# The second layer's first operands start 12 steps sooner and at another pace; the first batch's roots move from GpSimd to the Vector engine

## The chip, the cores and the metric

One core of one Trainium2 chip runs the whole program. The metric is the device time of one execution in microseconds (us), measured three times; the median counts. The engines are TensorE (PE; PEld is its weight load), the Vector engine (DVE), the Scalar engine (ACT), GpSimd (POOL) and SyncE (SP), which here only issues DMAs. Each engine takes its instructions strictly in the order in which the program was written for it, and waits where a semaphore tells it to.

## The reference: two layers of attention and feed-forward

```python
x = x + ga0 * attn0(norm(x)); x = x + gb0 * ffn0(norm(x))     # first layer
x = x + ga1 * attn1(norm(x)); x = x + gb1 * ffn1(norm(x))     # second layer
# attn1, for each batch of 8, 512 rows, 16 heads:
def exterior(p1, p2):                      # six "Pluecker" coordinates of a line
    L = p1[..., PI] * p2[..., PJ] - p1[..., PJ] * p2[..., PI]
    n = clip(norm(L, axis=-1), 1e-12)
    return L / n
write_lines = exterior(w1, w2); read_lines = exterior(r1, r2)
logits = q @ k.T * scale + (read_lines @ J @ write_lines.T) * decay_weights * bias_scale
```

ffn0 quantises its inputs to FP4 in blocks of 16 (a chain of nine DVE operations and one on GpSimd for each piece). x is 8 batches of 512 rows by 128 channels in float32.

## The kernel before

**Stages.** The first layer's attention (`attention0`) and feed-forward (`ffn0`) run in one interleaved stage; behind a barrier (`gate`, L74 and L81) the second layer's attention runs head by head. What each batch's heads need (scaled q, k, v and the lines; `operands_pe`, `operands_dve`, `operands_act`, `operands_pool` in `attention1`) is made beside other work. The operands of batch 0, and the first eleven steps of batch 1, are made ahead, in the tail of the first stage. They are what this change moves.

**Steps.** The order is written out by hand. Attention0 is a loop over 48 blocks `u` (32 blocks of 128 query rows, and 16 empty ones in which only the rest goes on). Beside it a common counter of steps, `f` from 0 to 215, advances 4.5 steps per block. In step `f` each engine first issues ffn0's work of that step and then `slot_<engine>(f)`. ffn0 has a period of 18 steps per batch; the last step of batch b's feed-forward on DVE, `2Y` at L913, is at step 85+18b: batches 4 to 7 at steps 157, 175, 193, 211. These four instructions serve below as mile posts (they start at 237.19, 264.13, 303.71 and 322.67 us).

**The ahead slots.** `operands_slot(f, behind)` says which operand step falls in step f. There are 27 of them (I number them k = 0 to 26). Before, they begin at FREE = 159 and fill two of every three steps, the other engines one step behind PE: on DVE k is at step 160 + 3(k//2) + k%2. From k = 16 on, batch 1's steps 0 to 10 are issued in the same slot. Of batch 0: k = 0, 1 statistics (DVE); 2 the scale of the norm (GpSimd); 3 normalised rows (ACT); 4 to 9 transposes and products (PE, ACT), with `std`, the split of q and k, on GpSimd at 6 and 7; 10 and 11 the products of the line coordinates `M` (GpSimd, L1404 and L1405); 12 their differences `L` and squares `sq` (GpSimd, L1412 to L1421); 13 the sum of squares and a bit-trick first guess of 1/sqrt (DVE, L1299 to L1303); 14 and 15 three Newton steps on `roots` and the product of `L` with them (GpSimd, L1426 to L1434); 16 and 18 transposes of `L` (PE, L1279), the copy `raw` (ACT, L1361 and L1364), decayed rows (DVE, L1312 to L1321); 19 and 20 the low halves (GpSimd, L1439 and L1440). SyncE then stores all this in DRAM and fetches it head by head.

**Buffers.** Attention0 uses buffers of the second layer: `roots` and `3xh` for its weights, `raw`, `L`, `sq` for its exponentials and outputs, and the `ring` for q, k, v. So `slot_*` waits in front of its first operand for attention0's last residual (`first.s_add`, GpSimd L591). The ring is cleared by ACT at steps 160 to 167 (`zero_act`, L1462) and filled by DMA afterwards.

## Time and profile before

| | |
|---|---|
| time, median of 3 runs | 1046.6 us (1043.72, 1048.62, 1046.6) |
| the profiled execution's own time | 1043.87 us |
| its span, first to last instruction | 1042.6 us |
| busy: PE, DVE, ACT, POOL | 867.4, 746.9, 657.5, 406.3 us |
| mean granted TensorE clock | 0.946 of full speed |
| first stage | to the barrier at 326.1 us |

The span is what the profile explains; 1.3 us of the execution lie outside it. All times in the rows are counted from the span's start. An engine's idle time matters only where that engine, or one that waits for it, sets the end of the stage.

### The profile page before, as it was taken

How to read it: one execution, taken by the hardware profiler on the slowest of the kernel's cores; microseconds unless marked ns; L12 is line 12 of the kernel's file. 1: busy time of each engine (PE TensorE's matmuls, PEld its weight loads, DVE VectorE, ACT ScalarE, POOL GpSimd, SP SyncE). 2: the span in 40 equal slices, each digit the busy share in tenths (PEclk: the TensorE clock that was granted, in tenths of full speed). 3: DMA queues.
4: the chain of work that ended last, by engine and by line, in shares of the span. 5: the costliest groups of instructions: out<-in, count | busy, mean ns of one | idle time of the engine just before them, and what ended most of it. 6: DMA issues, size and time to landing. Idle time of an engine off the chain costs nothing.

```text
span 1042.6 us, 25479 instructions
## 1 busy us (share of the span) xinstructions
PE 867.4 (83%) x9999; PEld 529.3 (51%) x9999; DVE 746.9 (72%) x1784; ACT 657.5 (63%) x1154; POOL 406.3 (39%) x664
## 2 busy tenths in 40 slices
PE   5688888876465798998989899898978868898987
PEld 2344455554343465665656566565555533444434
DVE  4776888898585778677786877868878547666554
ACT  4668888746133365756566575665656747685866
POOL 3043455456865544373553645444232210101000
PEclk8899999998766699999999999999999989999999
DMA  5000000000324262543425334261552000000000
GB/s 148 22 1 1 1 1 1 1 1 3 103 65 117 67 169 50 127 122 88 130 66 138 81 98 120 66 171 47 133 145 65 3 1 1 21 2 21 1 22 21
DMA packets 70698, 63.60 MB, mean 61 GB/s; under 512 B 30600, under 2 KB 62824, under 8 KB 70576
## 3 DMA queue, kind: packets, MB, share of 16 engines
q1 hardware_dynamic: 70064, 61.90, 22.1%
q8 instruction: 83, 1.36, 0.6%
q14 instruction: 39, 0.32, 0.1%
q10 hardware_dynamic: 512, 0.02, 0.0%
HBM read 34.02 MB, written 27.36 MB: 59 GB/s over the span
## 4 chain that ended last, share of the span: by engine, by line
PE 45%; DVE 11%; issue 6%; ACT 5%; POOL 2%; DVEq 0%; POOLq 0%; ACTq 0%
PE bank L2081 12%; PE bank L1662 7%; PE bank L1637 3%; PE bank L1610 3%; PE bank L1602 3%; PE bank L1618 3%; PE bank L1599 2%; PE bank L1592 2%; DVE bank L1745 1%; ACT 4g L2139 1%; PE bank L1628 1%; DVE 4f L2175 1%; PE bank L1670 1%; PE bank L1625 1%; DVE roots L1299 1%
## 5 line engine op out<-in xcount | busy, mean ns | idle before, releaser
L1823 ACT ACTIVATE ET<-bank 64x512 f32<-64x512 f32 x128 | 75.5, 590 | 102.3 <-PE bank L1628 101.5
L2162 DVE TENSOR_TENSOR act<-4f,act 128x512 f16<-128x512 f32 x96 | 66.4, 691 | 57.7 <-ACT act L2129 57.5
L1818 ACT ACTIVATE ET<-bank 128x768 f32<-128x768 f32 x128 | 103.2, 806 | 2.3
L1745 DVE TENSOR_TENSOR bank<-bank,W 128x256 f32<-128x256 f32 x128 | 54.7, 427 | 51.6 <-PE bank L1592 51.6
L1750 DVE TENSOR_TENSOR bank<-bank,WT 128x256 f32<-128x256 f32 x128 | 55.3, 432 | 49.9 <-PE bank L1618 49.9
L1755 DVE TENSOR_REDUCE mo<-bank 128x4 f32<-128x512 f32 x128 | 87.8, 686 | 2.7 <-PE bank L1602 2.5
L1662 PE MATMUL bank<-ET,vv 128*32 128x128 f32 (+2 forms) x1792 | 89.1, 323 | 0.8 <-DVE O L1780 0.8
L2129 ACT ACTIVATE act<-4f 128x512 f16<-128x512 f32 x96 | 60.4, 630 | 28.6 <-DVE 4f L2175 26.6
L1763 DVE TENSOR_REDUCE mo<-bank 128x3 f32<-128x384 f32 x128 | 70.0, 547 | 0.0
L1764 DVE TENSOR_REDUCE mo<-bank 128x3 f32<-128x384 f32 x128 | 70.0, 547 | 0.0
L1602 PE MATMUL bank<-maskq,identh 128*64 128x512 bf16 x256 | 62.7, 396 | 0.0
L2081 PE MATMUL bank<-act,std 128*128 128x512 f16 x256 | 57.9, 387 | 0.1
L1599 PE MATMUL bank<-ring 128*64 128x128 f16 x256 | 28.1, 236 | 34.8 <-DVE bank L1745 34.8
L2081 PE MATMUL bank<-act,cp 128*128 128x512 f16 x256 | 56.4, 379 | 0.0
L1662 PEld LDWEIGHTS bank<-ET,vv 128*32 128x32 f32 x1792 | 43.6, 109 | 23.8 <-issue 22.2
L1824 ACT ACTIVATE ET<-bank 64x256 f32<-64x256 f32 x128 | 48.6, 379 | 1.5
L2150 ACT ACTIVATE 4f<-bank,roots 128x512 f32<-128x512 f32 x64 | 43.3, 676 | 7.4 <-PE bank L2081 7.4
L1628 PE MATMUL bank<-maskk,identh 128*64 128x256 bf16 x256 | 47.3, 274 | 0.0
L1404 POOL TENSOR_TENSOR M<-cp 128x192 f32<-128x192 f32 (+2 forms) x48 | 23.8, 496 | 55.3 <-ACT cp L1355 55.3
L2199 POOL TENSOR_TENSOR X<-X,4Y 128x512 f32<-128x512 f32 x8 | 10.1, 1268 | 90.3 <-DVE 4Y L2188 90.3
L139 POOL TENSOR_TENSOR rstd<-ve,neghalf 128x4 f32<-128x4 f32 x8 | 9.3, 1164 | 92.2 <-DVE ve L121 92.2
L2081 PEld LDWEIGHTS bank<-act,std 128*128 128x128 f16 x256 | 25.5, 100 | 31.2 <-issue 3.5
(377 smaller groups left out, 2539.7 us busy)
## 6 DMA issues: line engine op xcount, KB each, us to landing
ring<-scr_q SPq DMA_DIRECT2D x16, 324.0 KB
QO<-scr_q SPq DMA_DIRECT2D x16, 324.0 KB
ring<-scr_a SPq DMA_DIRECT2D x16, 252.0 KB
KA<-scr_a SPq DMA_DIRECT2D x16, 252.0 KB
ring<-scr_k SPq DMA_DIRECT2D x16, 168.0 KB
KB<-scr_k SPq DMA_DIRECT2D x16, 168.0 KB
scr_a<-dk SPq DMA_DIRECT2D x8, 288.0 KB, 2.6
X<-in_x SPq DMA_DIRECT2D x8, 256.0 KB, 4.9
```

The source lines that it names most:

```text
L1602: m = pe.matmul(tiles(psD[z, :]), sh.identh[:, z], over(maskq, NT), start=False, stop=True, skip_group_check=True)
L1628: m = pe.matmul(half(psDT[z, :], 0), sh.identh[:, z], over(maskk, NT), start=False, stop=True, skip_group_check=True)
L1662: m = pe.matmul(psO[r:r + 32, c0:c1], vv[b % NV][:, v0:v0 + 32], ET[n % NE][:, e0:e0 + c1 - c0], start=c0 == 0, stop=k == NT - 1, skip_gro ...
L1745: dve.tensor_tensor(half(psD, 1), half(psD, 1), over(W[:, h * HB:(h + 1) * HB], NT), ALU.mult).then_inc(s_wq, 1)
L1755: dve.tensor_reduce(tiles(mo[g % 2][:, x * NT * NT:(x + 1) * NT * NT])[:, :, NT - 1], tiles(psD), AX.X, ALU.max).then_inc(s_ra, 1)
L1763: dve.tensor_reduce(to[:, 12:15], tiles(psX[:, 0:3 * P], 3), AX.X, ALU.max).then_inc(s_rb, 1)
L1764: dve.tensor_reduce(to[:, 6:11:2], tiles(psX[:, 512:512 + 3 * P], 3), AX.X, ALU.max).then_inc(s_rc, 1)
L1818: act.activation(ET[n % NE][:, T:SEG * P], psXT[:, 0:NP * P], ACT.Exp).then_inc(s_expo, 1)
L1823: act.activation(to[0:HB, :], psDT[0:HB, :], ACT.Exp)
L2081: m = pe.matmul(to, l, r, start=n == 0, stop=n == len(todo) - 1)
L2129: act.activation(act_[s][layer % 2][0][:, o * T:(o + 1) * T], f32_[f % 3], ACT.Copy).then_inc(s_hi, 1)
L2162: dve.tensor_tensor(lo, f32_[f % 3], hi, ALU.subtract).then_inc(s_lo, 1)
```

## The change

The slots begin at step 147 instead of 159 and fill every second step instead of two in three; GpSimd's slots move from one step behind PE to the same step as PE. On DVE, k is now at step 148 + 2k: k = 0 moves from 160 to 148, k = 13 from 179 to 174, k = 16 from 184 to 180, k = 20 from 190 to 188, and k = 26 from 199 to 200. The waits for attention0's last residual now stand in front of k = 12 on ACT and GpSimd; PE waits only for attention0's last v at k = 0. Attention0's output weights move from `3xh` to `dqn`, which is written later. For batch 0 the Newton steps and the product `L` times `roots` are issued on DVE, in k = 14 and 15; for the other batches they stay on GpSimd.

```diff
--- before.py
+++ after.py
@@ -614,7 +614,8 @@
     first = Thread()
     first.begin_act, first.begin_dve, first.scale_dve = begin_act, begin_dve, scale_dve
     first.s_x, first.s_rest, first.s_chans, first.s_rows = s_x, s_rest, s_chans, s_rows
-    first.pe, first.dve, first.act, first.pool, first.s_add, first.signals = on_pe, on_dve, on_act, on_pool, s_add, signals
+    first.pe, first.dve, first.act, first.pool, first.signals = on_pe, on_dve, on_act, on_pool, signals
+    first.s_v, first.s_proj, first.s_add = s_v, s_proj, s_add
     return first
@@ -950,13 +951,14 @@
     second = ffn0(c, t, sh, ahead, first)
     rest = second.rest
-    FREE = 159
+    BEGIN, FREE = 147, 159
+    LINES = 12
     def operands_slot(f, behind):
-        q, r = divmod(f - FREE - behind, 3)
-        n = 2 * q + r - ahead.slots
-        return n if r < 2 and -ahead.slots <= n < 0 else None
+        q, r = divmod(f - BEGIN - behind, 2)
+        return q - ahead.slots if r == 0 and 0 <= q < ahead.slots else None
     def beside(thread, slot, rest=iter(())):
         f = count()
@@ -969,22 +971,21 @@
     def slot_pe(f):
         n = operands_slot(f, 0)
         if n == -ahead.slots:
-            pe.wait_ge(first.s_add, B)
+            pe.wait_ge(first.s_v, B)
         if n is not None:
             ahead.pe(n)
     def slot_dve(f):
         n = operands_slot(f, 1)
+        if n in (-ahead.slots, H - ahead.slots):
+            dve.wait_ge(second.s_add, (n + ahead.slots) // H + 1)
         if n is not None:
-            b, begun = divmod(n + ahead.slots, H)
-            if begun == 0:
-                dve.wait_ge(first.s_add, B)
-                dve.wait_ge(second.s_add, b + 1)
             ahead.dve(n)
     def slot_act(f):
         n = operands_slot(f, 1)
-        if n == -ahead.slots:
+        if n == LINES - ahead.slots:
             act.wait_ge(first.s_add, B)
         if FREE < f <= FREE + 8:
@@ -993,8 +994,9 @@
             ahead.act(n)
     def slot_pool(f):
-        n = operands_slot(f, 1)
-        if n == -ahead.slots:
+        n = operands_slot(f, 0)
+        if n == LINES - ahead.slots:
             pool.wait_ge(first.s_add, B)
         if n is not None:
             ahead.pool(n)
@@ -1104,7 +1106,7 @@
     units = dk_[0:3, 0:G * KX // 2]
-    first_weights = roots, xh[:, 0:D], c.sb("bq", 2, at=held), s_w0
+    first_weights = roots, dqn_.bitcast(F32)[:, 0:D], c.sb("bq", 2, at=held), s_w0
     first_room = raw_.bitcast(F32)[:, 0:T], raw_.bitcast(F32)[:, T:2 * T], L[:, 0:T], sq[:, 0:T]
     ONES = (8 + 2 * RING + 4) * 16
     power = M[:, 0:H * HB], cp[:, 0:H * HB]
@@ -1301,7 +1303,13 @@
         dve.tensor_scalar(n2, n2, 1e-24, None, ALU.max).then_inc(s_n2, 1)
         dve.wait_ge(s_n2, 2 * b + 2)
         dve.tensor_scalar(rn.bitcast(I32), n2.bitcast(I32), -0.5, float(0x5F3759DF), ALU.mult, ALU.add).then_inc(s_rn, 1)
-        yield from blank(3)
+        yield
+        if b == 0:
+            dve.wait_ge(s_rn, 1)
+            yield from newton(dve, b)
+        else:
+            yield
+        yield
         for j in range(2):
             ps, hi, lo = psA[0:NR, :], part(raw, 2 - 2 * j), part(raw, 3 - 2 * j)
             dve.wait_ge(s_raw, 2 * b + j + 1)
@@ -1370,6 +1378,22 @@
             act.activation(to, x, ACT.Copy)
             act.activation(part(near, 0, T // 2), x_near, ACT.Copy).then_inc(s_d16, 1)
             yield
+    def newton(eng, b):
+        for i in range(3):
+            for k, (x_, y_) in enumerate(((rn, rn), (nh, n2))):
+                eng.tensor_tensor(nh, x_, y_, ALU.mult).then_inc(s_newton, 1)
+                eng.wait_ge(s_newton, 12 * b + 4 * i + k + 1)
+            eng.tensor_scalar(nh, nh, -0.5, 1.5, ALU.mult, ALU.add).then_inc(s_newton, 1)
+            eng.wait_ge(s_newton, 12 * b + 4 * i + 3)
+            eng.tensor_tensor(rn, rn, nh, ALU.mult).then_inc(s_newton, 1)
+            eng.wait_ge(s_newton, 12 * b + 4 * i + 4)
+            if i == 1:
+                yield
+        Lv = L.rearrange("p (s i h) -> p s i h", s=8, i=NL)
+        eng.tensor_tensor(Lv, Lv, rn.rearrange("p (s o h) -> p s o h", s=8, o=1).to_broadcast([P, 8, NL, H]), ALU.mult).then_inc(s_Ln, 1)
     def operands_pool(b):
         yield from blank(2)
@@ -1420,18 +1444,11 @@
             pool.wait_ge(s_d16, 2 * b)
         pool.tensor_tensor(sq, L, L, ALU.mult).then_inc(s_sq, 1)
         yield from blank(2)
-        pool.wait_ge(s_rn, b + 1)
-        for i in range(3):
-            for k, (x_, y_) in enumerate(((rn, rn), (nh, n2))):
-                pool.tensor_tensor(nh, x_, y_, ALU.mult).then_inc(s_newton, 1)
-                pool.wait_ge(s_newton, 12 * b + 4 * i + k + 1)
-            pool.tensor_scalar(nh, nh, -0.5, 1.5, ALU.mult, ALU.add).then_inc(s_newton, 1)
-            pool.wait_ge(s_newton, 12 * b + 4 * i + 3)
-            pool.tensor_tensor(rn, rn, nh, ALU.mult).then_inc(s_newton, 1)
-            pool.wait_ge(s_newton, 12 * b + 4 * i + 4)
-            if i == 1:
-                yield
-        pool.tensor_tensor(Lv, Lv, rn.rearrange("p (s o h) -> p s o h", s=8, o=1).to_broadcast([P, 8, NL, H]), ALU.mult).then_inc(s_Ln, 1)
+        if b:
+            pool.wait_ge(s_rn, b + 1)
+            yield from newton(pool, b)
+        else:
+            yield
         yield from blank(4)
         for j in range(2):
             width, x32_, x16, near32, near = (KX, dk32, dk, dkn32, dkn) if j == 0 else (T, dq32, dq, dqn32, dqn)
```

The line numbers of the changed file are 1 to 17 higher. Three places of the order follow.

DVE, where the operands begin (`3stats`, `3mv`: statistics of batch 0; `2stats`, `2mv`: ffn0's; `qa_`, `qb_`: ffn0's quantising; `h`: its hidden layer). Before:

```order
L726 BN_STATS 2stats<-X 128x6 x4
L633 TENSOR_SCALAR qb_scale<-qb_amax 128x44
L733 BN_AGGR 2mv<-2stats 128x2 x4
L736 TENSOR_SCALAR nmean<-2mv 128x4
L737 TENSOR_SCALAR 2ve<-2mv 128x4
L1285 BN_STATS 3stats<-X 128x6 x4
L636 RECIPROCAL qb_inv<-qb_scale 128x44
L1292 BN_AGGR 3mv<-3stats 128x2 x4
L1295 TENSOR_SCALAR 3nmean<-3mv 128x4
```

and now:

```order
L629 TENSOR_REDUCE qa_amax<-hm 128x32
L1287 BN_STATS 3stats<-X 128x6 x4
L825 TENSOR_TENSOR h<-bank,g 128x352
L655 TENSOR_TENSOR qb_u<-qb_u,qb_w 128x704
L634 TENSOR_SCALAR qa_scale<-qa_amax 128x32
L637 RECIPROCAL qa_inv<-qa_scale 128x32
L629 TENSOR_REDUCE qb_amax<-h 128x44
L1294 BN_AGGR 3mv<-3stats 128x2 x4
L1297 TENSOR_SCALAR 3nmean<-3mv 128x4
```

The statistics of batch 0 stood between ffn0's of the last batch; now they are 27 rows ahead of those, before attention0's last residual L534.

GpSimd, around the squares `sq` (`hq`, `xq`: ffn0's quantised rows; `X<-X,2Y`: its residual). Before:

```order
L1405 TENSOR_TENSOR M<-cp 128x4x16
L663 TENSOR_TENSOR hq<-qb_u,qb_scale 128x704
L1412 TENSOR_TENSOR L<-M 128x384
L1414 TENSOR_TENSOR L<-M 128x4x2x16
L1415 TENSOR_TENSOR L<-M 128x8x16
L1416 TENSOR_TENSOR L<-M 128x4x16
L1417 TENSOR_TENSOR L<-M 128x4x16
L1421 TENSOR_TENSOR sq<-L 128x768
L923 TENSOR_TENSOR X<-X,2Y 128x512
L1426 TENSOR_TENSOR roots<-roots 128x128 x2
```

and now:

```order
L1429 TENSOR_TENSOR M<-cp 128x4x16
L1436 TENSOR_TENSOR L<-M 128x384
L1438 TENSOR_TENSOR L<-M 128x4x2x16
L1439 TENSOR_TENSOR L<-M 128x8x16
L1440 TENSOR_TENSOR L<-M 128x4x16
L1441 TENSOR_TENSOR L<-M 128x4x16
L1445 TENSOR_TENSOR sq<-L 128x768
L664 TENSOR_TENSOR xq<-qa_u,qa_scale 128x512
L664 TENSOR_TENSOR hq<-qb_u,qb_scale 128x704
L924 TENSOR_TENSOR X<-X,2Y 128x512
L1403 TENSOR_TENSOR 3rstd<-3ve,neghalf 128x4
```

The squares stood behind the hidden rows `hq` of the same step; now they are ahead of the last batch's `xq`, and of that `hq`, and behind the residual comes the norm of batch 1 instead of the Newton steps.

DVE, from the roots to the rows that need them (`roots` = sum, guess and Newton's; `sq<-bank,Dk` = the decayed rows, which need the transposed `L`). Before:

```order
L636 RECIPROCAL qb_inv<-qb_scale 128x44
L1299 TENSOR_REDUCE roots<-sq 128x128
L1301 TENSOR_SCALAR roots<-roots 128x128
L1303 TENSOR_SCALAR roots<-roots 128x128
L639 TENSOR_SCALAR qb_inv<-qb_inv 128x44
L824 TENSOR_TENSOR h<-bank,g 128x352
L642 TENSOR_TENSOR qb_u<-h,qb_inv 128x704
L645 TENSOR_SCALAR qb_w<-qb_u 128x704
L824 TENSOR_TENSOR h<-bank,g 128x352
L648 TENSOR_SCALAR qb_w<-qb_w 128x704
L651 TENSOR_TENSOR qb_u<-qb_u,qb_w 128x704
L1312 TENSOR_TENSOR sq<-bank,Dk 96x128
```

and now, from ffn0's block maximum that stands behind the first two Newton steps:

```order
L629 TENSOR_REDUCE qb_amax<-h 128x44
L634 TENSOR_SCALAR qb_scale<-qb_amax 128x44
L1387 TENSOR_TENSOR roots<-roots 128x128 x2
L1389 TENSOR_SCALAR roots<-roots 128x128
L1391 TENSOR_TENSOR roots<-roots 128x128
L1396 TENSOR_TENSOR L<-L,roots 128x768
L637 RECIPROCAL qb_inv<-qb_scale 128x44
L640 TENSOR_SCALAR qb_inv<-qb_inv 128x44
L1320 TENSOR_TENSOR sq<-bank,Dk 96x128
L1320 TENSOR_TENSOR sq<-bank,Dk 96x256
L1320 TENSOR_TENSOR sq<-bank,Dk 96x384
```

Seven of ffn0's rows stood between the guess (L1303) and `sq<-bank,Dk`; now the third Newton step and the product stand there, and only two small rows between that product and `sq<-bank,Dk`.

## Rows read from the trace of the kernel before

**Rows 1.** Busy by stretch: us, PE, PEld, DVE, ACT, POOL, clock, DMA share, GB/s

```profile
213.69:237.19 23.50, 16.50 (x76) 11.07 (x76) 21.19 (x50) 8.76 (x18) 13.06 (x10) 0.93 0.00 0
237.19:264.13 26.94, 19.34 (x88) 13.32 (x88) 22.43 (x53) 19.05 (x31) 15.25 (x15) 0.87 0.03 5
264.13:303.71 39.58, 21.01 (x70) 13.83 (x70) 22.36 (x45) 10.23 (x21) 28.82 (x41) 0.66 0.26 79
303.71:322.67 18.96, 11.71 (x62) 9.21 (x62) 11.76 (x12) 4.35 (x9) 13.20 (x13) 0.83 0.74 196
```

**Rows 2.** Timeline: start, us, instruction, [idle before]; around the squares

```profile
264.64 0.59 POOL L1404 TENSOR_TENSOR M<-cp 128x192 f32<-128x192 f32 x1
...
274.68 1.47 POOL L1421 TENSOR_TENSOR sq<-L 128x768 f32<-128x768 f32 x1
...
276.18 1.45 DVE L1299 TENSOR_REDUCE roots<-sq 128x128 f32<-128x768 f32 x1 [7.49 <-POOL sq L1421]
```

**Rows 3.** Timeline: the roots on GpSimd and the hops behind them

```profile
278.23 1.55 POOL L1426 TENSOR_TENSOR roots<-roots 128x128 f32<-128x128 f32 x2 [0.86 <-DVE roots L1303]
...
285.52 1.80 POOL L1434 TENSOR_TENSOR L<-L,roots 128x768 f32<-128x768 f32 x1
...
287.38 1.09 PE L1279 MATMUL bank<-ident,L 128*96 128x128 f32 x4 [4.95 <-POOL L L1434]
...
289.23 1.08 DVE L1312 TENSOR_TENSOR sq<-bank,Dk 96x128 f32<-96x128 f32 x3 [6.96 <-ACT raw L1361]
```

**Rows 4.** Waits from 238.6 to 326.1 us: total, times, longest

```profile
POOL hq L663 <- DVE qb_u L654: 11.3, 3, 5.1
...
DVE 2Y L913 <- PE bank L884: 9.5, 3, 6.9
```

**Rows 5.** Timeline: GpSimd ahead of the squares

```profile
254.01 1.39 POOL L663 TENSOR_TENSOR hq<-qb_u,qb_scale 128x704 f32<-128x704 f32 x1 [4.47 <-DVE qb_u L654]
...
263.40 1.27 POOL L663 TENSOR_TENSOR xq<-qa_u,qa_scale 128x512 f32<-128x512 f32 x1 [2.89 <-DVE qa_u L654]
```

**Rows 6.** Timeline: what operations cost on DVE, by width

```profile
232.19 0.42 DVE L636 RECIPROCAL qb_inv<-qb_scale 128x44 f32<-128x44 f32 x1
...
232.81 0.17 DVE L639 TENSOR_SCALAR qb_inv<-qb_inv 128x44 f32<-128x44 f32 x1
233.27 0.88 DVE L642 TENSOR_TENSOR qb_u<-h,qb_inv 128x704 f32<-128x704 f32 x1
...
243.48 0.87 DVE L1285 BATCH_NORM_STATS2 3stats<-X 128x6 f32<-128x128 f32 x4
...
277.67 0.23 DVE L1301 TENSOR_SCALAR roots<-roots 128x128 f32<-128x128 f32 x1
...
303.71 0.69 DVE L913 TENSOR_TENSOR 2Y<-bank,rows 128x512 f32<-128x512 f32 x1 [2.25 <-PE bank L884]
...
310.08 1.90 DVE L642 TENSOR_TENSOR qb_u<-h,qb_inv 128x704 f32<-128x704 f32 x1
```

**Rows 7.** DVE's groups, 238.6 to 326.1 us: busy, mean ns, idle before

```profile
L642 DVE TENSOR_TENSOR qb_u<-h,qb_inv 128x704 f32<-128x704 f32 x5 | 5.8, 1166 | 0.1
...
L639 DVE TENSOR_SCALAR qb_inv<-qb_inv 128x44 f32<-128x44 f32 x5 | 3.2, 646 | 0.0
```

**Rows 8.** Timeline: TensorE's products of one form at two clocks

```profile
312.46 1.68 PE L884 MATMUL bank<-wdT,hqT 128*128 128x128 f32 x12
...
319.87 2.77 PE L884 MATMUL bank<-wdT,hqT 128*128 128x128 f32 x12
```

**Rows 9.** SyncE: ring filled, first store of lines, last issue; its wait

```profile
271.97 0.39 SPq L1174 DMA_DIRECT2D scr_q<-std  x1
...
301.10 0.34 SPq L1187 DMA_DIRECT2D scr_a<-dk  x1
...
319.98 1.42 SPq L1178 DMA_DIRECT2D scr_a<-std  x1
...
SPq L81 <- PEq L74: 3.3, 1, 3.3
```


## The prediction

> **What bounds the kernel now.** I read four views of the first stage, since all that the change moves is issued before its barrier at 326.1 us. First the busy time by stretch, cut at the mile posts L913 (steps 157, 175, 193, 211). The reader should see that the same 18 steps of feed-forward take 23.50, 26.94, 39.58 and 18.96 us, while DVE's busy time is 21.19, 22.43, 22.36 and 11.76 us [rows 1]: DVE fills the first two stretches, and in the third it works no more than in the second yet lasts 12.6 us longer. Second the timeline. DVE stands still twice: 7.49 us in front of the sum of squares, because GpSimd, which runs from 264.64 without a gap through M, hq and L, ends `sq` only at 276.15 [rows 2]; and 6.96 us in front of the decayed rows, because GpSimd works on the roots from 278.23 to 287.32, and then come PE's transpose and ACT's copy [rows 3]. Together 14.45 us. Third the waits: GpSimd's own hq waits 11.3 us for DVE, so behind each of these waits the feed-forward's chain stands too: they are on the path [rows 4]. Fourth the clock: TensorE was granted 0.87 in the second stretch and 0.66 in the third, a mix of 2.4 and 1.2 GHz with more of the lower one [rows 1]; before it fell, PE was idle more.
>
> **The change part by part.** Times of the profiled execution (1043.87 us, 1.3 us more than its span). It is 2.7 us below the median 1046.6; I work out a difference and take it from the median.
>
> (a) The first wait. The squares now stand 3 steps ahead of the sum (GpSimd 171, DVE 174) instead of one (178, 179). Is GpSimd done in time? Its work to the squares, from L913 at step 157: before, it was busy 15.25 of 26.94 us [rows 1] and waited 4.47 us for DVE ahead of 254.01 and 2.89 us ahead of 263.40 [rows 5]. Into this stretch now come M, L and sq (264.64 to 276.15 less hq 1.39, so 10.1 us); the norm's scale and shift go out (1.2 us). That is 24.2 of 27 us, with the last of it (xq at 263.40, hq) behind the squares and no longer ahead: so `sq` should end near 263, about when DVE comes to step 174 (just ahead of 264.13). I take the whole 7.49 us as gone; bounds 0 and 7.49.
>
> (b) The second wait. Between the guess and the product stand now DVE's own rows. Price of Newton on DVE: two-input float32 operations take 0.69 us at 512 columns and 0.88 at 704 [rows 6], so 0.99 ns per column, 0.31 us at 128 and 0.94 at 768; a one-input one at 128 columns takes 0.23 [rows 6]. 9 x 0.31 + 3 x 0.23 + 0.94 + 12 handovers of 0.04 (L1301 follows L1299 by that) = 4.9 us. On GpSimd it was 9.1. Bounds: 4.5, and 9.1 if DVE were as slow as GpSimd. This is new work on the fullest engine, so it counts in full. The hops remain: from the product's end (287.32) to L1312 (289.23) 1.9 us [rows 3], and of ffn0 only L636 and L639 (0.42 and 0.17) stand between [rows 6]: 1.3 us of wait. So 6.96 goes, 4.9 + 1.3 come: +0.8 gained. Bounds -4 (price 9.1, PE held up) and +2.
>
> (c) Batch 0's statistics (L1285 with 0.87 us, L1292 and two small rows, 1.5 us in all by an estimate from it and L639 [rows 6]) move out of step 160 to 148 and 150, where DVE has 21.19 of 23.50 us busy: mile post 157 comes 1.5 us later, and 175 gets it back. Nothing. Steps 147 to 159 of PE and ACT are covered: both are busy 16.5 and 8.8 of 23.5 us there [rows 1]. Likewise L1299 to L1303 (1.45 + 2 x 0.23 us) only change from the third stretch to the second. Bounds -1.5 and +1 (operand steps two apart give PE and ACT's hops room).
>
> (d) Sharing. DVE's rows get longer while GpSimd works: L642 took 1.90 us at 310.08 and 0.88 at 233.27 [rows 6]; over the stage's tail the means are 1166 and 646 ns for L642 and L639, against 0.88 and 0.17 undisturbed [rows 6, 7], that is 0.29 and 0.48 us more on each of 5. With seven such rows in a piece of ffn0 and five pieces in the tail that is about 13 us of lengthening (an estimate from these two), beside 57 us of GpSimd's work (rows 1, stretches two to four), of which 13 lay beside a standing DVE: 0.3 us per us shared. The 10.1 us of (a) were partly shared already (4 us), so 6 more are shared: 1.5 us lost. The 9.1 us of roots leave GpSimd, of which 4 were shared: 1.0 back. But the Newton rows meet GpSimd's hq, X and batch 1's norm too. I take 1.5 us lost in all. Bounds 0 and 5.
> The Trainium skill (GPSIMD Engine Reference, Key points) says that GpSimd shares its SBUF interfaces with the Vector engine and contends with those DVE instructions that run in a two-port mode or have two SBUF inputs. All nine Newton products and the final one have two such inputs: by this rule the division is just the kind that suffers, and it would speak for the upper bound of (b). The trace agrees as far as L642 (two inputs in SBUF) reaches 1.90 us. What the rule gives by itself, 4.9 us becoming up to 10, is within my bounds and in a rival below.
>
> (e) TensorE. ffn0's Y at 303.71 waited 2.25 us for PE [rows 6], whose products ran at the lower clock; 12 products L884 take 2.77 us there and 1.68 at the higher [rows 8]. With PE's idle gaps of some 5 us gone from the third stretch I expect the clock up from 0.66 and 1.3 us of this wait gone. Bounds 0 and 4 (the last chain hq, transpose, copy, L884 too, and the first steps behind the barrier).
>
> (f) SyncE. The stores wait for GpSimd's last low half (step 187, before 190). They and the fetches are 20.3 us of issue (301.10 to 321.40), after which SyncE waited 3.3 us at the barrier [rows 9]. The stage's end comes nearer by 8 us, but so do the stores, and 3 steps more: it stays off the path. The ring's filling, which is not moved, was over when L1174 was issued at 271.97 us [rows 9]; ACT first needs it now in step 184, which before stood at 289 us [rows 3] and now comes near 280. Covered, 0; bound -2.
> Newton for batches 1 to 7, waits behind the barrier: same rows, nothing.
>
> Sum: 7.49 + 0.75 + 0 - 1.5 + 1.3 = 8.0 us. 1046.6 - 8.0 = 1038.6. Mile posts: 238.7, 267.5, 296, 314.7, barrier 318.
>
> **The rivals.**
> R1, only one wait goes. GpSimd is late with `sq` by some us, or the transpose stands behind ffn0's products on PE, so that 3 to 5 us of the two waits live on. For it: GpSimd's room in (a) is 3 us, not more, and each of its rows may be stretched as well. Against it: DVE would be stretched with it. Gain 3 to 5: 1042.6 (1041.4 to 1046).
>
> R2, DVE and TensorE both run freer. Operand steps two apart let ffn0's chain through, the clock stays high into the first heads. For it: the fourth stretch has 18.96 us for only 11.76 of DVE work, 6.9 us of it one wait for PE [rows 1, 4]. Against it: that last wait is the end of a chain of hq, transposes and products, which nothing shortens but the clock. Gain 12 to 15: 1033.
>
> R3, slower. GpSimd becomes the bound in steps 160 to 171: its operand rows stand ahead of ffn0's hm, hq and xq, so that `sq`, and everything that DVE quantises afterwards, is late. DVE still waits 7.5 us at step 174; (b) costs 9.1 + 1.3 instead of 6.96 (-3.4) since DVE's products are stretched by GpSimd, (c) is not given back (-1.5), (d) costs 2. Together +6.9 us, less what TensorE gives: +5 to +7: 1052. It decides once `sq` ends 7 us behind DVE's L654 of step 174. Against it: 7.4 us in which GpSimd waited for DVE lie in that stretch [rows 5].
>
> R4, the change does nothing of weight: the stage's end is set by SyncE's stores or by the ring. Against it: (f). Gain 0 to 2; I count it with R1.
>
> **How the numbers follow.** About 0.5% (5.2 us) is what can be told from no change here. Forecast, gain of 5 to 11 us: 0.50. R1 with R4: 0.26. R2: 0.16. R3 and other losses: 0.08. Faster by over 0.5%: forecast and R2, a little of the former falling short: 0.65. Same: 0.27. Slower: 0.08. The range takes the forecast's own 1035.5 to 1041.5, R2 down to 1031 and R1, with R4, up to 1046.5.
>
> **What would show it.** Right: DVE's sum of squares with under 1 us of idle time before it; the twelve operations on the roots on DVE in about 4 us and the product in 0.95; in front of the decayed rows some 1.3 us left; third stretch near 29 us, second near 28.5; PEclk above 0.75 in the third. Wrong: over 3 us idle in front of the sum (R1, R3); Newton's rows at 0.6 us each (d); a first stretch longer by more than 2 us (c); hq waiting for GpSimd's own queue instead of for DVE (R3); SyncE last at the barrier (R4).

## The result: 0.5% faster, the lower edge of the forecast, and the profile after

| | before | after |
|---|---|---|
| median of 20 runs each, us | 1045.81 (1041.84 to 1051.1) | 1040.84 (1037.13 to 1043.6) |
| ratio, 95% interval | | 0.9951 (0.9935 to 0.9966) |
| the profiled execution, its span | 1043.87, 1042.6 | 1037.13, 1035.9 |
| mile posts, steps 157, 175, 193, 211 | 237.19, 264.13, 303.71, 322.67 | 236.52, 269.71, 299.40, 317.45 |
| barrier | 326.16 | 320.94 |
| the way, step 139 to the barrier | 112.47 | 109.20 |

The gain is 5.1 us (3.6 to 6.8), where 8.0 was forecast. From here on I compare "the way", the time from mile post 139 to the barrier, because all moved instructions lie in it and it varies little: its first stretch was 24.77 or 24.78 us in all eight kernels that begin at step 147. One stretch of it did vary by 1.7 us without its instructions having moved (experiment 2). The two profiled spans differ by 6.7 us, but 1.95 of these lie ahead of step 139 and 1.48 behind the barrier, among unchanged instructions.

The busy time by stretch of the changed kernel (us of the stretch, then PE, PEld, DVE, ACT, POOL with their counts, granted clock, DMA share, GB/s), cut at the same mile posts as [rows 1]:

```profile
211.74:236.52 24.78, 18.63 (x80) 12.08 (x80) 22.42 (x59) 10.95 (x23) 14.28 (x12) 0.86 0.00 0
236.52:269.71 33.19, 19.67 (x88) 14.47 (x88) 26.36 (x46) 16.63 (x26) 25.89 (x31) 0.85 0.13 38
269.71:299.40 29.69, 19.16 (x70) 11.43 (x68) 24.69 (x55) 11.00 (x22) 12.12 (x11) 0.66 0.29 89
299.40:317.45 18.05, 12.72 (x60) 11.35 (x60) 9.85 (x13) 3.78 (x8) 9.76 (x11) 0.72 0.71 174
```

Against [rows 1] the stretches changed by +1.28, +6.25, -9.89 and -0.91 us, together -3.27, which is the difference of the two ways. The third stretch fell as forecast (forecast 28.5 us, measured 29.69). The gain was lost in the second: forecast 28.8, measured 33.19. Its DVE busy time rose from 22.43 to 26.36 us, and its idle time from 4.51 to 6.83. To the 3.93 us of busy time the sum and the guess contribute 1.91, the statistics that moved out take 1.28 away, and the remaining 3.3 are rows that got longer.

The timeline of DVE in the changed kernel (start, duration, instruction, idle time before it), from the waits of the second stretch to the last result:

```profile
248.96 0.53 DVE L825 TENSOR_TENSOR h<-bank,g 128x352 f32<-128x352 f32 x1 [2.58 <-ACT g L815]
...
253.82 0.52 DVE L825 TENSOR_TENSOR h<-bank,g 128x352 f32<-128x352 f32 x1 [1.95 <-PE bank L800]
...
267.83 1.45 DVE L1301 TENSOR_REDUCE roots<-sq 128x128 f32<-128x768 f32 x1 [2.03 <-POOL sq L1445]
...
272.04 1.69 DVE L1387 TENSOR_TENSOR roots<-roots 128x128 f32<-128x128 f32 x2
273.76 1.18 DVE L1389 TENSOR_SCALAR roots<-roots 128x128 f32<-128x128 f32 x1
274.98 0.29 DVE L1391 TENSOR_TENSOR roots<-roots 128x128 f32<-128x128 f32 x1
275.30 0.62 DVE L1387 TENSOR_TENSOR roots<-roots 128x128 f32<-128x128 f32 x2
275.95 0.23 DVE L1389 TENSOR_SCALAR roots<-roots 128x128 f32<-128x128 f32 x1
...
278.79 0.96 DVE L1396 TENSOR_TENSOR L<-L,roots 128x768 f32<-128x768 f32 x1
...
281.62 1.08 DVE L1320 TENSOR_TENSOR sq<-bank,Dk 96x128 f32<-96x128 f32 x3 [1.32 <-ACT raw L1369]
...
299.40 0.69 DVE L914 TENSOR_TENSOR 2Y<-bank,rows 128x512 f32<-128x512 f32 x1 [2.89 <-PE bank L885]
...
317.45 0.69 DVE L914 TENSOR_TENSOR 2Y<-bank,rows 128x512 f32<-128x512 f32 x1 [7.89 <-PE bank L885]
```

Read it from the top. The two waits for `h` (2.58 and 1.95 us) name ACT's `g` and PE, not GpSimd. The wait in front of the sum is 2.03 us where 7.49 stood [rows 2]. The first Newton step takes 3.2 us (1.69, 1.18, 0.29), the second 1.2 (0.62, 0.23, 0.29) for the same arithmetic. In front of the decayed rows 1.32 us are left of 6.96 [rows 3]. The last two mile posts still wait for PE, 2.89 and 7.89 us.

The timeline of GpSimd in the changed kernel beside these rows:

```profile
253.90 0.59 POOL L1428 TENSOR_TENSOR M<-cp 128x192 f32<-128x192 f32 x1 [3.94 <-ACT cp L1363]
...
266.33 1.47 POOL L1445 TENSOR_TENSOR sq<-L 128x768 f32<-128x768 f32 x1
...
272.20 1.39 POOL L664 TENSOR_TENSOR hq<-qb_u,qb_scale 128x704 f32<-128x704 f32 x1 [3.39 <-DVE qb_u L655]
273.54 1.32 POOL L924 TENSOR_TENSOR X<-X,2Y 128x512 f32<-128x512 f32 x1
286.83 1.02 POOL L1403 TENSOR_TENSOR 3rstd<-3ve,neghalf 128x4 f32<-128x4 f32 x1 [11.97 <-DVE 3ve L1298]
...
311.06 0.32 POOL L1429 TENSOR_TENSOR M<-cp 128x64 f32<-128x64 f32 x1
311.34 1.39 POOL L664 TENSOR_TENSOR hq<-qb_u,qb_scale 128x704 f32<-128x704 f32 x1
```

GpSimd stood still for 3.94 us in front of ACT's copy of the points before it began on the lines, and ended the squares at 267.80. `hq` and the residual X lie exactly beside the two long Newton rows. Freed from the roots, it then idles 11.97 us. In the tail `hq` stands directly behind a row of line products, though DVE had its input ready at 309.6.

### The profile page after: what moved, and what is told of

Read it like the earlier page. It is cut to its first block, busy times and chain, and to the rows that moved or that the text cites. A ratio compares the mean times of both kernels' runs of the same rounds, so it can differ in the third digit from the quotient of the medians.

```text
span 1035.9 us, 25480 instructions
## 1 busy us (share of the span) xinstructions
PE 866.1 (84%) x9999; PEld 529.9 (51%) x9999; DVE 752.6 (73%) x1797; ACT 657.6 (63%) x1154; POOL 397.9 (38%) x651
## 4 chain that ended last, share of the span: by engine, by line
PE 45%; DVE 11%; issue 6%; ACT 5%; POOL 2%; DVEq 0%; POOLq 0%; ACTq 0%
PE bank L2098 12%; PE bank L1679 7%; PE bank L1654 3%; PE bank L1627 3%; PE bank L1619 3%; PE bank L1635 3%; PE bank L1616 2%; PE bank L1609 2%; DVE bank L1762 2%; ACT 4g L2156 1%; DVE 4f L2192 1%; PE bank L1645 1%; PE bank L1687 1%; PE bank L1642 1%; DVE roots L1301 1%
## 5 line engine op out<-in xcount | busy, mean ns | idle before, releaser
L2146 ACT ACTIVATE act<-4f 128x512 f16<-128x512 f32 x96 | 60.4, 630 | 28.3 <-DVE 4f L2192 26.2
L2216 POOL TENSOR_TENSOR X<-X,4Y 128x512 f32<-128x512 f32 x8 | 10.1, 1268 | 90.0 <-DVE 4Y L2205 90.0
L2098 PEld LDWEIGHTS bank<-act,std 128*128 128x128 f16 x256 | 25.8, 101 | 31.3 <-issue 3.9
```

What stands on the lines that cost most here:

```text
L2098: m = pe.matmul(to, l, r, start=n == 0, stop=n == len(todo) - 1)
L2146: act.activation(act_[s][layer % 2][0][:, o * T:(o + 1) * T], f32_[f % 3], ACT.Copy).then_inc(s_hi, 1)
```

## The experiments

Each has its theories' expectations as they stood before the run. Line numbers in the rows differ by up to 5 between kernels, since an edit adds lines.

**1 and 2. Which half of the change pays?** In the first, the new slots with the division of batch 0 back on GpSimd:

```diff
 # operands_dve(b)
-        if b == 0:
-            dve.wait_ge(s_rn, 1)
-            yield from newton(dve, b)
-        else:
-            yield
+        yield
 # operands_pool(b)
-        if b:
-            pool.wait_ge(s_rn, b + 1)
-            yield from newton(pool, b)
-        else:
-            yield
+        pool.wait_ge(s_rn, b + 1)
+        yield from newton(pool, b)
```

> The new slots, but batch 0's Newton steps and product stay on GpSimd. Theory A (most of the gain comes from the slots, the division adds little): GpSimd's 9.1 us start behind the guess at about 269.8 us, with hq in between, so the decayed rows start within 2 us of the changed kernel's 281.6; DVE waits 5 to 8 us there; third stretch 30 to 32 us against 29.7; time 1 to 3 us above the changed kernel, 2 to 4 us below the kernel before. Theory D (the division is what brought the gain): third stretch 34 us or more, time no better than before.

Measured: 1041.38 us, ratio 0.9951 (0.9932 to 0.9970); way 108.98 us, stretches 24.77, 33.15, 29.51, 18.06. These are the changed kernel's within 0.2 us, and the time is 0.5 us above it, not 1 to 3. Its timeline at the end of the roots, of GpSimd (the product) and of DVE (the decayed rows):

```profile
278.60 1.80 POOL L1392 TENSOR_TENSOR L<-L,roots 128x768 f32<-128x768 f32 x1
...
282.27 1.08 DVE L1316 TENSOR_TENSOR sq<-bank,Dk 96x128 f32<-96x128 f32 x3 [7.75 <-ACT raw L1365]
```

DVE stands 7.75 us in front of the decayed rows while GpSimd divides; in the changed kernel it works 6.4 us on the roots and stands 1.32. The trade is even: once the slots are moved, the division on DVE adds nothing.

In the second, the division on DVE in the old slots, GpSimd again one step behind PE:

```diff
-        q, r = divmod(f - BEGIN - behind, 2)
-        return q - ahead.slots if r == 0 and 0 <= q < ahead.slots else None
+        q, r = divmod(f - FREE - behind, 3)
+        n = 2 * q + r - ahead.slots
+        return n if r < 2 and -ahead.slots <= n < 0 else None
 # slot_pool(f)
-        n = operands_slot(f, 0)
+        n = operands_slot(f, 1)
```

> The old slots (from step 159, two in three), with the division on DVE. Theory A: DVE still waits 7.5 us for the squares; behind it 7 us of wait are exchanged for 5 to 6 us of Newton rows and a wait of 1 to 2 us for the transpose: third stretch 38.5 to 40 us against 39.58, time 0 to 1.5 us below before. Theory D: third stretch 36 us or less, 3 us or more faster.

Measured: 1041.99 us, ratio 0.9957 (0.9939 to 0.9976); way 111.17 us. By the way it gains 1.3 us, by the ratio 4.5. The wait in front of the sum stands at 6.66 us (7.49 before), and the third stretch came to 36.92 us, between what the two theories expected and nearer to D's. Its second stretch lasted 28.63 us, where 26.94 stood in [rows 1], with instructions that had not moved. The 1.7 us are one wait of DVE for PE, 3.06 us in front of the `h` at 258.14 where 1.37 stood: from 254 to 258 us TensorE was granted 0.59 and 0.56 of its clock, and 1.00 in the same four microseconds of the kernel before. Without this dip the way would have gained 3.0 us. Its DVE timeline shows the price of the division with GpSimd out of the way from 278.5 us on:

```profile
280.51 0.61 DVE L1388 TENSOR_TENSOR roots<-roots 128x128 f32<-128x128 f32 x2
281.15 0.23 DVE L1390 TENSOR_SCALAR roots<-roots 128x128 f32<-128x128 f32 x1
281.42 0.29 DVE L1392 TENSOR_TENSOR roots<-roots 128x128 f32<-128x128 f32 x1
...
284.65 0.96 DVE L1397 TENSOR_TENSOR L<-L,roots 128x768 f32<-128x768 f32 x1
```

Three times 0.61, 0.23 and 0.29 and then 0.96 are 4.4 us, and from 280.51 to the product's end at 285.6, with one row of ffn0 (0.53) between, 4.6: the forecast's 4.9 or a little less. And behind the product no wait of DVE for the transposed lines is left, since ffn0's rows stand there. Here the division on DVE does gain, and about as much as the slots alone (3.0 and 3.5 us by the way, 4.5 and 5.1 by the ratio). The two halves together bring no more than either: their gains don't add.

**3. Is GpSimd too late with the squares, and what does its work beside DVE cost?** This kernel leaves out part of the computation: eight of the twelve line products and four of the five differences of batch 0 (a memset at the start is added).

```diff
+                if b == 0 and x < 2:
+                    continue
...
-        pool.tensor_tensor(Lv[:, w], Mv[:, w, 0], Mv[:, w, 1], ALU.subtract)
+        if b:
+            pool.tensor_tensor(Lv[:, w], Mv[:, w, 0], Mv[:, w, 1], ALU.subtract)
...
```

> Leaves out 8 of the 12 products of line coordinates and 4 of the 5 differences of batch 0 on GpSimd (about 6 us of its work in steps 167 to 171), adds one memset at the start. Theory A (the second stretch, 33.2 us where I had 28.8, is long because GpSimd ends the squares late and lengthens DVE's rows): no wait in front of the sum of squares, DVE's rows from 257 to 266 us shorter by 1 to 2 us in total, second stretch 29 to 30.5 us. Rival P (it is long because ffn0's hidden rows wait for TensorE and ACT, behind operand products and the clearing of the ring): only the wait of 2.0 us goes, second stretch 31 to 32 us.

Measured: 1036.87 us, ratio 0.992 (0.9898 to 0.9942); way 105.32. The second stretch of that kernel, by windows, and one of its DVE rows:

```profile
237.51:265.81 28.30, 18.37 (x88) 13.12 (x88) 23.51 (x47) 16.62 (x26) 17.32 (x19) 0.91 0.03 6
```

```profile
257.79 0.21 DVE L640 TENSOR_SCALAR qa_inv<-qa_inv 128x32 f32<-128x32 f32 x1
```

The stretch fell from 33.19 to 28.30 us. DVE's idle time fell by 2.04 us (the wait for the squares is gone) and its busy time by 2.85 (26.36 to 23.51), with the same rows. `L640` at 257.79 took 0.21 us; in the changed kernel the same row took 1.24. The wait for `h` (2.58 us in front of its row at 249.95) stayed, so it isn't GpSimd's work that makes it. The theory of GpSimd's lateness and the lengthening holds, a little beyond its expected size. The rival, that only the 2.0 us go, falls; what it says of the clearings is true of another 3.0 us of the same stretch (experiment 10). Of the 4.9 us won here 1.3 were lost in the third stretch, which lasted 30.96 us.

**4 to 6. The tail and the sum.** Fourth, GpSimd's slot k = 26 (line products of batch 1) goes from step 199 to 205, behind the last `hq`:

```diff
+        if n == -1:
+            n = None
+        if f == LAST_LINES:     # 205
+            n = -1
```

> The changed kernel, with GpSimd's last operand slot (batch 1's first products of line coordinates) moved from step 199 to 205, behind ffn0's last hq. Theory T (the last hq at 311.3 us started 1.8 us after DVE was ready, since the products stood ahead of it): it starts at once, the barrier comes 1.5 to 2 us sooner, time 1.5 to 2 us below the changed kernel. Rival: TensorE or DVE has its own end there and the barrier moves by under 0.5 us.

Measured: 1036.25 us, ratio 0.9904 (0.9879 to 0.993); way 105.91, last stretch 14.69 instead of 18.05. Its last products and mile post, of PE and DVE, and then the changed kernel's:

```profile
308.34 1.68 PE L885 MATMUL bank<-wdT,hqT 128*128 128x128 f32 x12
...
313.13 1.68 PE L885 MATMUL bank<-wdT,hqT 128*128 128x128 f32 x12
...
314.84 0.69 DVE L914 TENSOR_TENSOR 2Y<-bank,rows 128x512 f32<-128x512 f32 x1 [4.81 <-PE bank L885]
```

```profile
307.64 2.77 PE L885 MATMUL bank<-wdT,hqT 128*128 128x128 f32 x12
...
314.64 2.77 PE L885 MATMUL bank<-wdT,hqT 128*128 128x128 f32 x12
```

`hq` began at 310.11 and no longer behind six products, and the wait of the last mile post fell from 7.89 to 4.81 us. The stretch gained 3.4 us. Counted from its first mile post `hq` began 2.0 us sooner, which is the expected gain. The other 1.4 us are TensorE's clock, 0.88 over this stretch for 0.72: the last twelve products took 1.68 us instead of 2.77, and three transposes ahead of them 0.52 instead of 0.85. The first group of twelve isn't on the path, for in experiments 3 and 5 it took 1.68 and 1.72 us too and the stretch lasted 17.79 and 17.93. The fast last group came with this edit in experiments 4, 6 and 8, but not in 9, 11 and 12, which have the edit too (2.73 to 2.77 us there). So what decides the clock of this group stays open.

Fifth, the sum and the guess one step later, the wait for the squares with them:

```diff
-        yield from blank(12)
+        yield from blank(12 if b else 13)
 ...                                # sum, guess
-        yield
+        if b:
+            yield
```

> The changed kernel, with batch 0's sum of squares and guess on DVE one slot later (step 176 instead of 174, behind ffn0's rows of steps 175 and 176). Theory A (DVE's 2.0 us of wait for GpSimd's squares are lost time, since three of ffn0's rows could have been done in it): no wait in front of the sum; second and third stretch together 60.9 us instead of 62.9; GpSimd's hq of step 177 starts 3 to 4 us sooner and no longer lengthens Newton's rows, which take 4 us in all instead of 6.4; barrier 2 to 4 us sooner. Rival W (the wait only moves on, to the transpose of L or to TensorE's products): barrier within 0.7 us.

Measured: 1040.32 us, ratio 0.9952 (0.9932 to 0.9971); way 109.01. The wait for the squares is gone and nothing is gained: second and third stretch are together 62.82 us, against 62.88. Its timeline, GpSimd and DVE, shows where the 2 us went:

```profile
265.97 2.19 POOL L1446 TENSOR_TENSOR sq<-L 128x768 f32<-128x768 f32 x1
266.87 2.04 DVE L655 TENSOR_TENSOR qb_u<-qb_u,qb_w 128x704 f32<-128x704 f32 x1
...
269.79 1.38 POOL L664 TENSOR_TENSOR hq<-qb_u,qb_scale 128x704 f32<-128x704 f32 x1
...
270.31 0.94 DVE L1303 TENSOR_SCALAR roots<-roots 128x128 f32<-128x128 f32 x1
...
271.13 1.27 POOL L924 TENSOR_TENSOR X<-X,2Y 128x512 f32<-128x512 f32 x1
...
271.29 1.20 DVE L1305 TENSOR_SCALAR roots<-roots 128x128 int32<-128x128 int32 x1
```

`L655` takes 2.04 us instead of 0.89, `L1303` 0.94 and `L1305` 1.20 instead of 0.23 each. `L1303` and `L1305` end 0.08 and 0.09 us behind the GpSimd row beside them (`hq`, X), and `L655`, 0.89 us long when alone, 0.75 us behind `sq`. The wait became lengthening, 2.8 us of it. Newton's rows and the product, which now meet no GpSimd row, took the expected 4.4 us.

Sixth, both edits:

> The sum of squares one slot later and GpSimd's last operand slot behind the last hq (the two edits of the runs before together). If the two are independent, stretch from step 139 to the barrier 109.2 - 3.3 - 2 to 4 = 102 to 104 us, and the time about 0.988 of the kernel before. If the later one only used the same slack: 105 us or more.

Measured: 1038.22 us, ratio 0.9932 (0.9905 to 0.9959); way 104.89, so the later sum is worth 1.0 us on top of the tail. The ratio is worse than the fourth's while the way is better; the intervals overlap.

**7. Is an earlier beginning better still?** `BEGIN = 143` in place of 147, nothing else.

> The changed kernel with all slots four steps sooner still (from step 143). Theory A: GpSimd's rows for the squares keep their distance of three steps from the sum, so the wait of 2 us stays or shrinks by under 1 us; the last slot is at step 195, so the products stand ahead of the last hq no more and the barrier gains as in the tail experiment, 2 to 3.5 us. Rival F (DVE is full up to step 157, and more rows there cost their own length): first stretch longer by 1 us more, no gain at the barrier.

Measured: 1034.03 us, ratio 0.9896 (0.9871 to 0.9922); way 102.80. The way gained 6.4 us on the changed kernel's where 2 to 3.5 were expected, and with a first stretch of 24.87 us the rival F falls. Its second and third stretch by windows:

```profile
237.97:273.06 35.09, 16.78 (x72) 12.34 (x72) 29.14 (x60) 15.40 (x24) 24.96 (x29) 0.73 0.14 40
273.06:295.82 22.76, 20.38 (x89) 14.35 (x90) 21.68 (x42) 12.12 (x24) 15.07 (x13) 0.74 0.44 127
```

The division now falls wholly into the second stretch, which is only 1.9 us longer than in the changed kernel; the third is 6.9 us shorter. DVE is idle in it for 1.1 us, against 5.0 in the changed kernel, and the mile post at its end waits no more for PE.

**8 and 10. Who makes `h` late?** ACT's eight clearings of the ring stand in steps 160 to 167, ahead of ffn0's `g`. They move to 168 to 175, in the eighth on top of the sixth's edits, in the tenth alone:

```diff
-        if FREE < f <= FREE + 8:
-            ahead.zero_act(f - FREE - 1)
+        if CLEAR < f <= CLEAR + 8:          # CLEAR = 167
+            ahead.zero_act(f - CLEAR - 1)
```

> As the run with both edits, and ACT clears the ring in steps 168 to 175 instead of 160 to 167. Theory C (ACT's clearing stands in front of ffn0's silu and holds up the hidden rows, for which DVE waits 2.6 and 1.9 us): these two waits fall to 1.5 to 3 us in total, second stretch 1.5 to 3 us shorter. Against it stands the ring's filling, which ends about 12 us later, near 285 us: if ACT has to wait for it at step 184, or SyncE comes last at the barrier, the gain is gone or the barrier is later by up to 3 us.

> The changed kernel in which only ScalarE's eight clearings of the ring move from steps 160-167 to 168-175. Theory Z: the clearings stand ahead of g on ScalarE, h waits for g on PE, and DVE waits for h (2.58 and 1.95 us in the second stretch); with them gone these waits are about 1.2 us each or less, and second and third stretch together take 60 instead of 62.9 us, the way from step 139 to the barrier 106.3 instead of 109.2. Rival: GpSimd's lateness with the squares, which here stands unchanged, takes the time back: the wait in front of the sum grows from 2.0 to 4 or 5 us and the two stretches stay at 62 to 63 us.

Measured: the eighth 1033.65 us, ratio 0.9892 (0.9866 to 0.9918), way 102.37; the tenth 1036.57, ratio 0.9919 (0.9894 to 0.9944), way 105.75 with 59.41 us for second and third stretch together. ACT's timeline in the changed kernel, then DVE's in the tenth:

```profile
247.04 1.47 ACT L1479 ACTIVATE ring<-3hT 128x1536 f32<-128x1536 f32 x1
248.41 0.44 ACT L815 ACTIVATE g<-bank 128x352 f32<-128x352 f32 x1
```

```profile
248.65 0.53 DVE L825 TENSOR_TENSOR h<-bank,g 128x352 f32<-128x352 f32 x1 [1.20 <-ACT g L815]
...
265.89 1.45 DVE L1301 TENSOR_REDUCE roots<-sq 128x128 f32<-128x768 f32 x1 [2.03 <-POOL sq L1445]
```

In the changed kernel the largest clearing stands directly ahead of `g` at 248.41. With the clearings gone the two waits of 4.5 us are one of 1.20. The wait for the squares stayed at 2.03 and did not grow: GpSimd's own start on the lines depended on the same ACT (the 3.94 us above). So the rival falls. Alone the edit is worth 3.5 us of way, on top of the sixth's edits 2.5: most of this gain adds to the others.

**9, 11 and 12. All edits together.** The ninth is the eighth with `BEGIN = 143`; in the eleventh the clearings are back at steps 160 to 167 (`CLEAR = 159`), in the twelfth at 164 to 171 (`CLEAR = 163`). What the first expectation calls the last low half is GpSimd's slot k = 26, the products of experiment 4.

> The sum one step later, the last low half behind the last hq, the clearings 8 steps later, and in addition the first operands' beginning at step 143 instead of 147. If the four edits act on different waits their gains add up: the earlier beginning saved 6.4 us of which 1.5 lay in the last stretch, so 139 to barrier comes to 102.4 - 4.9 = 97.5 us and the kernel to about 1029. Rival: all of them draw on the same idle time of DVE, which is then used up (its busy time is the bound), and the way stays at 100 to 102 us, the kernel at 1032 to 1034.

> As the version with the beginning at step 143 and the clearings at 168-175, but with the clearings back at steps 160-167. Theory G: there ScalarE ended the last five clearings only at 272.8 us, the queue's 12.3 us of issue began then, and ScalarE's decayed values stood 7.9 us for the ring's filling, with g and so DVE's h (6.0 us) behind them. With the clearings at 160-167 that wait and the 6.0 us are gone, the third stretch falls from 30.4 to 22-24 us and the way from step 139 to the barrier to about 100.5 us (the 102.8 of the earlier beginning less 2 for the tail). Rival: the wait is only one of several that the crowded third stretch has, and it stays above 27 us, the way above 104.

> The same with the clearings at steps 164-171. Theory G: the fifth to eighth now stand ahead of ScalarE's 10 us wait for PE, the last ends near 260 us, the filling lands by 277, before the decayed values are asked for at about 281.5, so nothing waits for the ring, and of DVE's waits for h in the second stretch half is saved: second and third stretch together 1 to 2.5 us shorter than with the clearings at 160-167, the way 98.5 to 99.5 us. Rival: one of the clearings is still behind the long wait, and ScalarE waits for the ring by 2 us or more.

| | CLEAR | us | ratio (95%) | way | third stretch |
|---|---|---|---|---|---|
| 9 | 167 | 1039.51 | 0.9934 (0.991 to 0.9959) | 108.42 | 30.36 |
| 12 | 163 | 1036.36 | 0.9904 (0.988 to 0.9928) | 103.28 | 24.62 |
| 11 | 159 | 1031.06 | 0.9865 (0.9838 to 0.9892) | 101.43 | 22.76 |

The timelines of ACT, the queue and DVE in the ninth, then in the twelfth and the eleventh, show the cause:

```profile
266.37 0.49 ACT L903 ACTIVATE hqT<-bank 128x384 f32<-128x384 f32 x1 [10.01 <-PE bank L876]
...
269.44 3.37 ACT L1484 ACTIVATE ring<-3hT 128x1024 f32<-128x1024 f32 x3
...
282.71 2.60 SPq L1231 DMA_DIRECT2D scr_k<-ring  x2
...
289.38 0.84 ACT L1383 ACTIVATE dk<-sq 96x768 f16<-96x768 f32 x1 [7.88 <-DMA scr_k<-ring]
...
290.97 0.52 DVE L825 TENSOR_TENSOR h<-bank,g 128x352 f32<-128x352 f32 x1 [6.04 <-ACT g L815]
```

```profile
266.54 1.48 ACT L1484 ACTIVATE ring<-3hT 128x1536 f32<-128x1536 f32 x1
...
277.86 2.54 SPq L1231 DMA_DIRECT2D scr_k<-ring  x2
...
284.38 0.84 ACT L1383 ACTIVATE dk<-sq 96x768 f16<-96x768 f32 x1 [3.11 <-DMA scr_k<-ring]
```

```profile
266.44 2.61 SPq L1231 DMA_DIRECT2D scr_k<-ring  x2
...
281.47 0.83 ACT L1383 ACTIVATE dk<-sq 96x768 f16<-96x768 f32 x1
```

In the ninth the last clearings stand behind a 10 us wait of ACT for PE (its row at 266.37) and end at 272.8. Only then does the queue issue the ring's filling (20 DMAs, the last of them in the row at 282.71), and ACT's decayed values wait 7.88 us for it, with `g` behind them and DVE 6.04 us behind that. In the twelfth one clearing (266.54) still stands behind that wait: 3.11 us. In the eleventh all are through by 256.6 and the values are taken at 281.47 without a wait. In the ninth neither of its two theories was right: the edits neither added nor ran into DVE's busy time, a third resource came in. The eleventh came out as expected (third stretch 22.76; way 101.4 for 100.5), the twelfth as its rival said. The eleventh beats both kernels of this study, by 1.35% of the one before (1.08 to 1.62). From experiments 7 and 8 its time can't be told apart, for the intervals overlap.

## Why the forecast was right in its direction and too high by 3 us

The measured 1040.84 us lies inside the forecast's own 1035.5 to 1041.5. In part that is luck: by the ways, which place each microsecond, 3.27 us were gained where 8.0 were forecast, and a gain of 3.27 us belongs to R1 (3 to 5 us). The parts, by the steps of the forecast:

| step | forecast | measured |
|---|---|---|
| (a) wait for the squares | +7.49 | +5.46 |
| (b) wait for the roots | +0.75 | -1.0 |
| (c) statistics | 0 | 0 |
| (d) lengthening of other rows | -1.5 | -1.2 |
| (e) TensorE: mile post 211's wait, fourth stretch | +1.3 | +0.3 |
| other waits in the second stretch | | -0.3 |
| sum | 8.0 | 3.3 |

**(a) The first wait: 5.46 of 7.49 us gone.** I had counted GpSimd's room by adding up its work (24.2 of 27 us) and took it to run without a gap and at its old pace. Neither was so. It waited 3.94 us for ACT's copies of the points, and its line rows and squares took 12.5 us (253.90 to 267.80 less 1.38 of `hq`) where the same rows had taken the 10.1 counted, now that they stood beside a working DVE. So the squares ended at 267.80 instead of near 263. ACT was late partly because its clearings stand ahead of those copies: with them moved (experiment 10) the wait for ACT fell to 0.74 us, and GpSimd ended the squares 28.3 us behind the mile post of step 157 instead of 31.3. But DVE came sooner by as much, the line rows took 12.5 us again, and the 2.03 us in front of the sum stayed. So ACT's lateness made the stretch longer; what was left of this wait is rather the stretched line rows', since it went when they were left out (experiment 3).

**(b) The second wait: the step that failed.** The hop's wait was right to 0.02 us (1.32 for 1.3), and the price was right where GpSimd is quiet: 4.4 us of rows in experiment 2. In the changed kernel the rows took 6.4 us, because the first step meets `hq` and X: 1.69 + 1.18 + 0.29, and then 1.2 us for each of the next steps. With the handovers 8.0 us stand where 6.96 stood. Of the two marks set, "about 4 us" failed, and "Newton's rows at 0.6 us each" came for the first three rows only. Experiment 1 shows the same from outside: with the division back on GpSimd nothing is lost. Experiment 5 shows it from inside: where Newton's rows meet no GpSimd row they take 4.4 us.

**(c) The statistics: right.** The first stretch grew by 1.28 us (forecast 1.5), and the second has them no more.

**(d) Sharing: net near the forecast, by two errors that cancel.** In the second stretch rows lengthened by 3.3 us; experiment 3 gives 2.85 of it to two thirds of GpSimd's line work. In the third, DVE's busy time rose by 2.33 us though 6.39 came and only 1.91 went, so its other rows shortened by 2.15, where 1.0 was forecast. The rate of 0.3 us per us shared is not what the rows show. A row of 0.23 us that meets a GpSimd row of 1.3 us may wait for its end, so short rows lose most for their length, and the division is a chain of them. The Trainium skill (SBUF — State Buffer, Who interferes with whom) says that the port pair that both engines share is taken for a whole instruction, the loser blocks, and scalar operations in a two-port mode can be among the losers, not only those with two SBUF inputs. The trace agrees with that rule: `L1303`, `L1305` and `L1389` end 0.08 or 0.09 us behind GpSimd's rows.

**(e) TensorE: failed.** The clock of the third stretch stayed at 0.66, and the mile post waited 2.89 us, 2.25 before. I expected PE's gap in front of the transposed lines to shrink with DVE's. It did not, for PE waits for the product whichever engine makes it. PE's timeline in the changed kernel, beside 4.95 us in [rows 3]:

```profile
279.80 1.09 PE L1281 MATMUL bank<-ident,L 128*96 128x128 f32 x4 [5.26 <-DVE L L1396]
```

The fourth stretch gained 0.91 us, although its clock fell from 0.83 to 0.72.

**(f) SyncE and ring: right for this change.** The queue waited 2.9 us at the barrier (3.3 before) and the ring was ready. The margin was not large: operands 4 steps sooner and clearings 8 steps later made ACT wait 7.9 us for the ring (experiment 9).

The ratio says 5.1 us, the ways 3.27, and the 1.8 us between are found in no stretch. All the other kernels but one also have a ratio 0.8 to 3.5 us better than their way, so the way in the one profile of before is perhaps a little short; this is not shown. One source of such differences the traces do show, a dip of TensorE's clock in instructions that nobody moved. The two stretches between steps 85 and 121 took 27.05 us each, and in six of the kernels one of them took 28.7. In experiment 6 it is this row of DVE, which waited 0.46 us at the same place in the changed kernel:

```profile
181.93 0.69 DVE L518 TENSOR_REDUCE nm<-bank 128x1 f32<-128x512 f32 x1 [2.16 <-PE bank L471]
```

From 176 to 180 us TensorE was granted 0.53 and 0.62 of its clock there, and 1.00 in the changed kernel. Experiment 2's second stretch lost its 1.7 us in the same way. Why the clock dips in one kernel's profile and not in another's is open.

**The rivals.** R1 (3 to 5 us of the waits live on, 1042.6) described the mechanism better than the forecast did: it named the late `sq` and the stretched rows. Of the waits, though, only 2.0 us lived on beyond the 1.3 that the forecast left, and the rest of what was missing was the price of the division. The measured 1040.8 lies between the two. R2 fell: the clock did not rise. R3 fell: `sq` ended 2 us behind DVE, not 7. R4 fell, since the queue waited at the barrier.

## What to carry to other kernels

When a wait for another engine is removed, add that engine's own waits to its work, and what its rows gain in length beside their new neighbours (here 10.1 us became 12.5), and follow the waits to the engine behind (here ACT's clearings set both GpSimd's start and DVE's `h`): moving those eight rows gave 3.5 us, as much as the whole change by the same measure. Moving a chain of short operations from GpSimd to DVE paid where GpSimd was quiet beside them (experiment 2) and not where it worked (the changed kernel against experiment 1); moving just the waiting instruction turns the wait into lengthening. And every edit that draws work forward shortens the time of whatever was covered by it, so the cover must be priced again each time.

## What the runs showed that I had not expected

- A DVE row with one input takes 0.23 us alone and 1.18 or 1.20 beside GpSimd (`L1389`, `L1305`): up to five times, against twice for the 704-wide rows [rows 6]. The blocking goes both ways: in experiment 5 `sq` took 2.19 us on GpSimd beside `L652`, and 1.47 otherwise.
- Twelve products of one form took 2.77 us twice in the changed kernel's tail and 1.68 us twice in experiment 4, where only six GpSimd rows had moved. With [rows 8] the same group appears at either price at the same place of the program. A shorter chain can be paid twice, but need not be: in three of the six kernels with this edit the last group stayed slow.
- From the last clearing until ACT can go on with the filled ring 16.6 us pass (272.81 to 289.38 in experiment 9), of which 12.5 are issue on the queue (272.83 to 285.31).
